# One core, eight batches of attention and a feed-forward: the statistics of the next input moved ahead of the reciprocal of the softmax sums, with every engine's order drawn up anew

## The diff under test

`ratio` keeps only the reciprocal; its product becomes a function of its own, `ratio_whole`, that may stand elsewhere. On VectorE, `x_stats(b + 1)`, the statistics of the next batch's input, stood behind slot 2; it now stands ahead of slot 0 and of the reciprocal, and slot 0 behind both. The orders of all engines are new around that. No operation is added or taken away, and `FULL` has other numbers but as many. Of the new orders this is the stretch around the turn and the end of the last batch on VectorE; the rest moves single calls by one to some slots.

```diff
@@ VectorE
                     e.reciprocal(srec[:], ssum[:, b % 2]).then_inc(ratioed, 1)
+
+            def ratio_whole(b):
+                if here(b):
                     e.wait_ge(ratioed, 2 * b + 1)
                     e.tensor_tensor(sone[:], ssum[:, b % 2], srec[:], ALU.mult).then_inc(ratioed, 1)
...
-                slot(0), ratio(b - 1), slot(1)
-                slot(2), x_stats(b + 1), f1_last(b - 2, 6), slot(3), f1_last(b - 2, 7)
+                x_stats(b + 1), ratio(b - 1), ratio_whole(b - 1), slot(0), slot(1)
+                slot(2), f1_last(b - 2, 6), slot(3), f1_last(b - 2, 7)
                 slot(4), slot(5)
-                slot(6), slot(7), project(b - 1, 0)
-                slot(8), slot(9), y_stats(b - 1, HALVES[0])
+                slot(6), slot(7)
+                slot(8), project(b - 1, 0), slot(9), y_stats(b - 1, HALVES[0])
...
@@ VectorE, last batch
-            ratio(b - 1), slot(0), slot(1)
+            slot(0), ratio(b - 1), ratio_whole(b - 1), slot(1), f1_last(b - 2, 6)
...
-            slot(60), slot(61), ratio_half(1), f1_last(b - 1, 6), y_half(0), f1_last(b - 1, 7), gate_half(1, 0)
-            project(b, 1), y_stats(b, HALVES[1]), gate_half(2, 0), gate_half(3, 0)
-            norm(1, 1, y, y, b, HALVES[1]), add(1, y, b, HALVES[1]), sum_stats(b, HALVES[1])
-            norm(2, 1, y, xb[:, b % XB], b, HALVES[1]), y_half(1), gate_half(1, 1), slot(62), gate_half(2, 1)
-            gate_half(3, 1), y2_stats(b - 1, HALVES[0]), f1_half(0, 0), y2_stats(b - 1, HALVES[1]), slot(63)
+            slot(60), slot(61), ratio_half(1), f1_last(b - 1, 6), y_half(0), f1_last(b - 1, 7), project(b, 1)
+            y_stats(b, HALVES[1]), norm(1, 1, y, y, b, HALVES[1]), gate_half(1, 0), add(1, y, b, HALVES[1])
+            sum_stats(b, HALVES[1]), gate_half(2, 0), norm(2, 1, y, xb[:, b % XB], b, HALVES[1])
+            gate_half(3, 0), slot(62), slot(63), y_half(1), y2_stats(b - 1, HALVES[0]), gate_half(1, 1)
...
@@ TensorE
-                slot(0), f1(b - 2, 6), f1(b - 2, 7), slot(1)
-                slot(2), o_t(b - 1, 0), o_t(b - 1, 1), slot(3)
-                slot(4), slot(5), project(b - 1, 0), project(b - 1, 1)
+                slot(0), f1(b - 2, 7), slot(1)
+                slot(2), slot(3), o_t(b - 1, 0), o_t(b - 1, 1)
+                slot(4), slot(5), project(b - 1, 0)
...
-                slot(60), slot(61)
-                slot(62), f1(b - 1, 5), slot(63)
+                slot(60), slot(61), f1(b - 1, 5)
+                slot(62), f1(b - 1, 6), slot(63)
...
@@ ScalarE
-                f1(b - 2, 4), slot(0), f1(b - 2, 5), slot(1)
-                slot(2), f1(b - 2, 6), slot(3)
-                slot(4), f1(b - 2, 7), o_t(b - 1, 0), o_t(b - 1, 1), slot(5)
+                f1(b - 2, 5), slot(0), slot(1), f1(b - 2, 6)
+                slot(2), slot(3), f1(b - 2, 7)
+                slot(4), o_t(b - 1, 0), o_t(b - 1, 1), slot(5)
```

More of the change, by code:

```diff
@@ L19 @@
 PAIRS = 32
-IDLE, FULL = (25, 6, 4), (22, 23, 29, 31, 34, 36, 37, 40, 43, 44, 67, 70, 74, 86, 87, 91, 93, 95, 98, 100, 101,
-                           104, 107, 108, 110, 111, 113, 116, 118, 123, 127)
+IDLE, FULL = (25, 6, 4), (20, 29, 32, 35, 38, 41, 43, 45, 68, 70, 71, 72, 74, 84, 90, 93, 96, 97, 99, 102, 105,
+                           107, 109, 111, 112, 113, 115, 120, 123, 126, 127)
 NS = 5
@@ new lines, in tensor @@
+                slot(6), project(b - 1, 1), slot(7), project(b - 1, 2)
+                slot(8), slot(9), project(b - 1, 3)
+                slot(10), slot(11), f2(b - 2, 0, 0)
+                slot(12), slot(13), f2(b - 2, 0, 1)
+                slot(14), f2(b - 2, 1, 0), slot(15)
+                slot(16), f2(b - 2, 1, 1), slot(17)
+                slot(18), slot(19), f2(b - 2, 2, 0), x_t(b + 1, 0), x_t(b + 1, 1)
+                slot(20), slot(21)
+                slot(22), f2(b - 2, 2, 1), slot(23)
@@ new lines, in tensor @@
+                slot(24), f2(b - 2, 3, 0), slot(25), y_t(b - 1, 0)
+                slot(26), slot(27), f2(b - 2, 3, 1)
+                slot(28), y_t(b - 1, 1), q_k(b + 1, 0), slot(29)
+                slot(30), slot(31), q_k(b + 1, 2)
+                slot(32), gate(b - 1), slot(33)
+                slot(34), q_k(b + 1, 1), slot(35), gate_t(b - 1)
+                slot(36), slot(37), value(b + 1, 0), value(b + 1, 1)
+                slot(38), slot(39)
+                slot(40), q_k(b + 1, 3), slot(41)
@@ L455, in tensor @@
+                slot(42), value(b + 1, 2), slot(43)
+                slot(44), value(b + 1, 3), slot(45)
+                slot(46), masked_t(b - 1), slot(47), f1(b - 1, 0)
                 slot(48), f1(b - 1, 1), slot(49)
-                slot(50), slot(51), f1(b - 1, 2)
-                slot(52), slot(53), f1(b - 1, 3)
-                slot(54), slot(55)
+                slot(50), f1(b - 1, 2), slot(51)
+                slot(52), slot(53)
+                slot(54), slot(55), f1(b - 1, 3)
                 slot(56), slot(57)
@@ L472, in more_banks @@
                     banks.append(ps[i])
[L475 to L505, removed]
@@ L506, in tensor @@
-            slot(62), project(b, 3), f2(b - 1, 0, 1), f2(b - 1, 1, 0), f2(b - 1, 1, 1), f2(b - 1, 2, 0)
-            f2(b - 1, 2, 1), f2(b - 1, 3, 0), y_half(1), f2(b - 1, 3, 1), masked_t_half(0), slot(63)
-            gate_half(1), f1_half(0, 0), gate_t_half(1), f1_half(0, 1), f1_half(0, 2), f1_half(0, 3)
+            slot(0), f1(b - 2, 7), slot(1), o_t(b - 1, 0)
+            slot(2), o_t(b - 1, 1), slot(3)
+            slot(4), slot(5), project(b - 1, 0)
+            slot(6), project(b - 1, 1), slot(7)
@@ new lines, in tensor @@
+            slot(8), project(b - 1, 2), project(b - 1, 3), f2(b - 2, 0, 0), slot(9)
+            slot(10), slot(11)
+            slot(12), slot(13), f2(b - 2, 0, 1)
+            slot(14), f2(b - 2, 1, 0), slot(15)
+            slot(16), slot(17), f2(b - 2, 1, 1)
+            slot(18), slot(19), f2(b - 2, 2, 0)
+            slot(20), slot(21), f2(b - 2, 2, 1)
+            slot(22), slot(23)
+            slot(24), slot(25), y_t(b - 1, 0)
+            slot(26), y_t(b - 1, 1), slot(27), f2(b - 2, 3, 0)
@@ new lines, in tensor @@
+            slot(28), slot(29), gate(b - 1)
+            slot(30), gate_t(b - 1), slot(31)
+            slot(32), f2(b - 2, 3, 1), slot(33)
+            slot(34), slot(35)
+            slot(36), o_half(0), project(b, 0), slot(37), project(b, 1), masked_t(b - 1)
+            slot(38), slot(39), f1(b - 1, 0)
+            slot(40), slot(41)
+            slot(42), slot(43), f1(b - 1, 1)
+            slot(44), slot(45), f1(b - 1, 2)
+            slot(46), slot(47)
+            slot(48), slot(49), f1(b - 1, 3)
@@ new lines, in tensor @@
+            slot(50), slot(51), f1(b - 1, 4)
+            slot(52), slot(53)
+            slot(54), slot(55), f1(b - 1, 5)
+            slot(56), slot(57)
+            slot(58), f1(b - 1, 6), slot(59), f1(b - 1, 7), f2(b - 1, 0, 0), more_banks(), y_half(0), o_half(1)
+            gate_half(0), project(b, 2), slot(60), slot(61), project(b, 3)
+            slot(62), gate_t_half(0), f2(b - 1, 0, 1), f2(b - 1, 1, 0), f2(b - 1, 1, 1), f2(b - 1, 2, 0)
+            f2(b - 1, 2, 1), f2(b - 1, 3, 0), y_half(1), f2(b - 1, 3, 1), masked_t_half(0), gate_half(1)
@@ L509, in tensor @@
+            f1_half(0, 0), gate_t_half(1), slot(63), f1_half(0, 1), f1_half(0, 2), f1_half(0, 3)
             masked_t_half(1), f1_half(1, 0), f1_half(1, 1), f1_half(1, 2), f2_last(0), f1_half(1, 3), f2_last(1)
@@ L663, in scalar @@
                 slot(16), slot(17)
[L664 to L672, removed]
+                slot(18), slot(19)
+                slot(20), f2(b - 2, 0), slot(21), x_t(b + 1, 0)
+                slot(22), x_t(b + 1, 1), slot(23)
+                slot(24), slot(25)
+                slot(26), slot(27)
+                slot(28), y_t(b - 1, 0), slot(29), f2(b - 2, 1)
+                slot(30), y_t(b - 1, 1), slot(31), q_k(b + 1, 0)
+                slot(32), slot(33)
+                slot(34), q_k(b + 1, 2), gate(b - 1), slot(35)
                 slot(36), q_k(b + 1, 1), logits(b - 1), slot(37)
-                slot(38), gate_exp(b - 1), slot(39), value(b + 1, 0)
-                slot(40), slot(41)
-                slot(42), q_k(b + 1, 3), slot(43)
+                slot(38), gate_exp(b - 1), slot(39)
+                slot(40), value(b + 1, 0), slot(41)
+                slot(42), slot(43), q_k(b + 1, 3)
                 slot(44), slot(45)
-                slot(46), masked_t(b - 1), value(b + 1, 1), slot(47)
+                slot(46), value(b + 1, 1), masked_t(b - 1), slot(47)
                 slot(48), f1(b - 1, 0), slot(49)
                 slot(50), slot(51)
[L681 to L686, removed]
+                slot(52), slot(53)
+                slot(54), f1(b - 1, 1), slot(55)
+                slot(56), slot(57)
+                slot(58), slot(59), f1(b - 1, 2)
+                slot(60), f1(b - 1, 3), slot(61)
+                slot(62), slot(63), f1(b - 1, 4)
             b = B - 1
```

(89 more changed lines are left out.)

19 lines of the change are left out of this document (10 added, 9 removed).

## What the kernel has to compute

```python
x_proj = (x @ w_in.T + b_in).reshape(b, l, h, -1)        # x here is layernorm(input)
q, k, v = jnp.split(x_proj, 3, axis=-1)
att = jnp.einsum('blhd,bmhd->blmh', q, k) * scale
att = jax.nn.softmax(att, axis=2)
opt = jnp.einsum('blmh,blhd->blhd', att, v).reshape(b, l, d)
a = opt @ w_out.T + b_out
x = x + layernorm(a)
logits = jnp.einsum('bsd,ed->bse', x, gate_W) + gate_b
top1 = jnp.argmax(jax.nn.softmax(logits, axis=-1), axis=-1)
base = jnp.einsum('bsd,fd->bsf', x, wi_W) + wi_b
for i in range(8):                                         # experts: a LoRA of rank 4 each
    lora = (x @ lora_A[i].T) @ lora_B[i].T
    out += (top1 == i) * (relu(base + lora) @ wo_W.T + wo_b)
x = x + layernorm(out)
```

## Baseline

| | before |
|---|---|
| time, median of three | 537.91 us |
| the profiled execution | 539.01 us, span 537.2 us |
| TensorE matmuls busy | 512.8 us, 95% |
| VectorE busy | 473.9 us, 88% |
| ScalarE busy | 453.8 us, 84% |
| GpSimd busy | 344.9 us, 64% |
| granted TensorE clock, mean | 0.997 of full speed |

### One profiled run, no edit

How to read it: one execution, slowest core, us unless ns; L and a number is a source line. 1 busy time by engine, 2 the same in 40 slices (tenths; PEclk the granted TensorE clock), 3 DMA queues, 4 the chain that set the end, 5 groups by cost and what they waited for, 6 DMA issues and landing times.

```text
span 537.2 us, 8929 instructions
## 1 busy us (share of the span) xinstructions
PE 512.8 (95%) x2752; PEld 410.2 (76%) x2752; DVE 473.9 (88%) x1005; ACT 453.8 (84%) x1238; POOL 344.9 (64%) x544
## 2 busy tenths in 40 slices
PE   8999989999999999999999999999999999999995
PEld 6746555688898769876897779876897777678995
DVE  4598999988999899998999899999999899995455
ACT  3599998999899998999899998999899988895230
POOL 5697047415973788539972798449971888497462
PEclk9999999999999999999999999999999999999998
DMA  6694353026220635036230625035310760210011
GB/s 215 205 224 131 95 142 78 2 51 168 53 82 2 157 80 156 2 78 158 60 99 1 163 74 157 1 97 138 80 39 6 177 171 1 65 54 1 1 40 40
DMA packets 22691, 47.63 MB, mean 89 GB/s; under 512 B 5266, under 2 KB 13586, under 8 KB 22004
## 3 DMA queue, kind: packets, MB, share of 16 engines
q1 hardware_dynamic: 21956, 45.95, 32.5%
q10 hardware_dynamic: 432, 0.59, 0.4%
q0 software_dynamic: 256, 0.52, 0.4%
HBM read 8.24 MB, written 4.19 MB: 23 GB/s over the span
## 4 chain that ended last, share of the span: by engine, by line
PE 42%; ACT 35%; DVE 9%; SPq 4%; issue 3%; POOL 3%; DMA 1%; POOLq 0%; ACTq 0%
ACT ps L523 26%; PE pu L199 20%; PE ps L227 8%; PE pu L283 4%; PE ps L199 3%; DVE nmax L735 3%; SPq L1199 3%; ACT qk L537 3%; PE pu L239 2%; PE ps L206 2%; DVE st L777 2%; ACT y L590 2%; DMA stack<-qk 1%; ACT vo L545 1%; POOL y L1029 1%
## 5 line engine op out<-in xcount | busy, mean ns | idle before, releaser
L523 ACT ACTIVATE ps<-ps,nmax 128x512 f32<-128x512 f32 x512 | 348.9, 721 | 19.2 <-DVE nmax L735 18.3
L735 DVE TENSOR_REDUCE nmax<-ps 128x1 f32<-128x512 f32 x512 | 322.3, 680 | 17.4 <-PE ps L227 16.8
L227 PE MATMUL ps<-stack 128*128 128x512 f32 x512 | 184.6, 418 | 3.9 <-ACT ps L523 3.2
L523 ACT ACTIVATION_READ_ACCUMULATOR ps<-ps,nmax 128x1 f32 x512 | 137.6, 269 | 0.0
L227 PEld LDWEIGHTS ps<-stack 128*128 128x128 f32 x512 | 93.5, 189 | 33.5 <-ACT ps L523 20.9
L199 PEld LDWEIGHTS pu<-wo_r,inter 128*128 128x128 f32 x696 | 88.3, 188 | 2.8
L199 PE MATMUL pu<-wo_r,inter 128*128 128x256 f32 x696 | 90.4, 282 | 0.0
L199 PE MATMUL pu<-yT,wi_r 128*128 128x512 f32 x336 | 87.4, 395 | 0.4 <-ACT xn L590 0.4
L199 PEld LDWEIGHTS pu<-yT,wi_r 128*128 128x128 f32 x336 | 63.1, 189 | 14.1 <-ACT xn L590 0.7
L206 PE MATMUL ps<-ones_r 128*128 128x512 f32 x132 | 55.3, 461 | 6.2 <-ACT ps L523 5.1
L206 PEld LDWEIGHTS ps<-ones_r 128*128 128x128 f32 x132 | 25.9, 199 | 32.4 <-ACT ps L523 26.2
(11 more groups left out here) (154 smaller groups left out, 701.5 us busy)
## 6 DMA issues: line engine op xcount, KB each, us to landing
stack<-qk SPq DMA_DIRECT2D x256, 128.0 KB, 2.5
xb<-in_x SPq DMA_DIRECT2D x7, 512.0 KB, 3.7
out_y<-xb SPq DMA_DIRECT2D x7, 512.0 KB, 3.6
xb<-in_wo SPq DMA_DIRECT2D x1, 1024.0 KB, 7.8
vo<-in_wi SPq DMA_DIRECT2D x2, 512.0 KB, 7.0
oT<-in_wqk ACTq DMA_DIRECT2D x1, 512.0 KB, 4.9
xb<-in_x SPq DMA_DIRECT2D x4, 128.0 KB, 4.8
stack<-qk SPq DMA_DIRECT2D x8, 64.0 KB, 2.5
```

The lines of the kernel that those rows point to most:

```text
L227: e.matmul(ps[i % NS][:], st[:, 1 - p, c, t * 128:(t + 1) * 128], st[:, 2, c, :], start=True, stop=True).then_inc(scored, 1)
L523: e.activation(ps[i % NS][:], ps[i % NS][:], ACT.Exp, bias=nmax[:, i % 8:i % 8 + 1], accum_out=ssum[:, b % 2, t, h:h + 1]).then_inc(exped, 1)
L735: e.tensor_reduce(nmax[:, i % 8:i % 8 + 1], ps[i % NS][:], AX_X, ALU.max, negate=True).then_inc(maxed, 1)
```

## Forecast, written ahead of the run

All engines are nearly full between turns, TensorE resting 1.3 us in 62, so only waits at the turn can go. About 1.3 us won there less 0.3 us for start and end: 537.9 - 1.0 = 536.9 us, range 533.6 to 540.4 us.

## Measured

About level: a run takes 0.26% less time than it did.

The kernel after takes 536.20 us, median of 8 runs (535.71 to 537.59), the kernel before 537.84 us on the same chip (537.70 to 538.23). The ratio is 0.9974, with a 95% interval of 0.9965 to 0.9983: faster by 0.26%, 1.6 us by the medians. The profiled execution took 535.71 us, with a span of 533.9 us and a mean granted clock of 0.994.

The account below looks back on a forecast made before the run.

Parts of the forecast that it names:

- That the turn is where the order makes the engines wait: Between turns all engines are nearly full; time can be won only where the order makes TensorE wait, at the turn.
- The bound of little more than 1.3 us per batch: In 62 us between turns TensorE rests 1.3 us; no operation goes away, so little more can be won per batch.
- What the turn could give: At four or five full turns, 0.4 us of ScalarE's transpose waits won, 0.1 us lost: 0.3 us net, about 1.3 us.
- The 0.1 us of loss: At each such turn, 0.1 us lost because the product comes later behind the statistics.
- The lead: VectorE's little lead over the last exponential at the turn; under 1.77 us, product, scaled V and transposes come later.
- The product's 1.72 us: At the turn VectorE spends 0.55 us on the reciprocal and 1.72 us on its product, 2.27 us without a maximum.
- The statistics ahead of the reciprocal: At the turn, 1.77 us of statistics move into VectorE's lead, so the maxima behind the product follow each other undisturbed.
- the very cost that the prediction set against the gain: Slot 0's maximum moves behind statistics, reciprocal and product: 4.04 us without a maximum against 2.27 before; ScalarE holds two ahead.
- The start and the end: Kernel's start and end are reshuffled with no clear sign; 0.3 us given back for them.
- within 0.2%: Outcome class for the whole kernel's time against before, where the 536.9 us forecast lay; chance 0.30.
- The strongest way to the other side: No VectorE lead, product 1.1 us later, TensorE waits unfilled at six turns: about 543 us, say 541.5 with other moves.

## Review

### Why the prediction came near, and which of its steps failed

**The main cause.** The kernel went from 537.84 to 536.20 us, and what it gained is that ScalarE no longer waits at the turn from one batch to the next. It does 56.1 us of work per batch in both kernels and is idle for 2.9 us away from the turn in both; at the turn it was idle for 0.73 us before and for 0 us after, and the period of a batch fell from 59.78 to 58.97 us. The 0.73 us were two waits for transposes. The first, 0.39 us, hung on the product of the softmax sums and their reciprocal, by which V is scaled: it took VectorE 1.72 us, though it needs 0.23 us by itself, because it was held until a GpSimd subtraction was over, and ended 0.08 us behind it. The second, 0.33 us, hung on a low part of the feed-forward, the small remainder that VectorE takes from a matmul's result and by whose reading the PSUM bank of the second transposes becomes free; it stood behind the held product, two maxima and the next input's statistics (1.77 us).

What shows it are three runs. In the kernel before with the product alone moved two maxima later, it ended no sooner but the low part started sooner: the second wait went, ScalarE's idle time at the turn was 0.38 us and the period about 59.4 us. In the kernel before with the GpSimd subtraction moved behind the scaling of V, the product took 0.23 us and both waits were gone, with the statistics where they had been; there VectorE got a new wait of 1.14 us for GpSimd, and the period was 59.9 us. In the kernel after with the statistics put back behind the maximum of slot 2, the product was held for only 0.28 us, the wait for the second transposes came back with 0.37 us, and the period was 59.42 us.

**That the turn is where the order makes the engines wait** was right: in a full period of the middle, ScalarE's idle time outside it did not change (2.89 and 2.86 us). The bound of little more than 1.3 us per batch, TensorE's rest in 62 us, held as well: 0.81 us came.

**What the turn could give** was mis-sized. The prediction took 0.4 us of transposes' waits, less 0.1 us for a later product, as the gain per batch, 0.3 us in all. Measured are 0.73 us of ScalarE's waits and 0.81 us of period. It saw only the first of the two waits, and it did not see the second, 0.33 us, for the transposes behind the low part. The 0.1 us of loss had the wrong sign. The lead was indeed short: VectorE reached the statistics 0.73 us ahead of the end of the last exponential, and the reciprocal started 1.00 us behind that end, against 0.04 us before. But the product behind it was no longer held, and ended 1.78 us after the last exponential (310.52 against 308.74 us) where it had ended 2.34 us after it before (312.32 against 309.98 us).

**The product's 1.72 us** was taken as its cost: the prediction counted 2.27 us for reciprocal and product, and with the statistics 4.04 us without a maximum. This step failed: with the new order 2.34 us pass there without a maximum (308.10 to 310.44 us), against 2.28 us before. A product of two 128x64 tiles that takes 0.23 us at one turn, 0.94 us at another and 1.72 us at five is held, and the 2.40 us of subtraction beside it said by what. The Trainium skill, in "SBUF — State Buffer", section "SBUF: two separate sides", has VectorE and GpSimd share one port pair under an exclusive lock, which a VectorE operation with two SBUF inputs also needs against a GpSimd operation that reads SBUF; whoever starts first keeps it for the whole instruction. By that rule, the trace agrees: the product with two SBUF inputs ended 0.08 us behind the subtraction, the reciprocal with one took its 0.55 us beside it, and none of the maxima, which read PSUM, was stretched.

**The statistics ahead of the reciprocal** were expected to win in VectorE's lead over the last exponential. That is not enough by itself. With VectorE's new turn and all other orders of before, ScalarE waited for no transposes but 0.67 us for the first maximum behind the product, the very cost that the prediction set against the gain, and the period fell by only 0.13 us. The kernel took 539.88 us against 537.45 us; in its trace the time was lost in the first full period, from the reciprocal of the first turn to that of the second, which was 2.7 us longer than before. With everything new and only the statistics back, 0.45 us of the 0.81 us per period were gone. So the gain needs both. What the other orders bring can be read in the traces: the subtraction starts 1.40 us ahead of the reciprocal instead of 0.18 us, and 1.82 us with the statistics ahead of it, and two feed-forward copies on ScalarE (1.21 us) stand right behind the last exponential and cover the stretch without a maximum. Which single move among the new orders carries this was not tried.

**How dear that place is** shows in two more runs of the new kernel. With the product worked out seven times, 1.56 us longer, the period rose by 1.57 us and the kernel took 548.07 us. With the statistics behind the low parts instead, they stood ahead of a later maximum, ScalarE waited 0.75 us for it, the period was 59.7 to 59.9 us and the kernel took 540.13 us.

**The start and the end** were given 0.3 us of loss. In the traces the first full period lost 1.05 us (58.27 to 59.32 us) and the end behind the last reciprocal won 1.0 us (107.6 to 106.6 us). At the first turn ScalarE now waits 1.23 us for the first maximum behind the product, a wait that was not there before. It is not the whole cause of the loss: with the new orders and the statistics put back that wait is gone and the first full period is still 59.23 us. The rest was not tried.

**The luck in the number.** The four periods between won 3.7 us in the traces (the last of them 1.25 us, in part because the last batch has no statistics ahead of its reciprocal). The spans of the two traces differ by 3.3 us, the medians by only 1.6 us. The traced run of before was 1.2 us above its median and that of after 0.5 us below, and the first reciprocal, at 73.21 and 73.50 us in these two, stood anywhere from 71.48 to 73.50 us in the traces of all nine kernels that were run; with one trace of each it stays open how much was lost ahead of it. So the forecast of 536.9 us was near the 536.2 us measured partly because a gain per batch nearly three times too small stood against losses elsewhere that were too small as well; and "within 0.2%" was narrowly passed, by 0.26%.

**The strongest way to the other side** was a VectorE without lead, a product 1.1 us later and 1.1 us of waiting for transposes at six turns. Added up from 537.9 us that is 544.5 us and not the 543 us that the prediction gives. The late reciprocal came, 1.00 us behind the last exponential, but at the turns of the middle no wait with it, since the product needed 1.49 us less. With VectorE's turn alone in the kernel before, the reciprocal was as late (1.01 us), the product ended 2.34 us behind the last exponential as it had before, and ScalarE waited for a maximum and for no transposes.

### What to carry to other kernels

Before costing an instruction from its row, compare its shortest and its longest duration, and look at what GpSimd does when it is long: a VectorE operation of 0.23 us that reads two SBUF tiles and ends just behind a 2.4 us GpSimd operation is a wait that the profile counts as busy. Where several engines are nearly full, take the engine whose work is the same in both kernels, and split its idle time by stretch; here that told where each of nine kernels lost time in a batch. It did not give the whole time: two kernels with a shorter period than before, by 0.37 and 0.13 us, took 0.5 and 2.4 us longer, as they lost more at the first turns or at the end. A move between full engines is worth what it does to the one wait that ends last there, and the same move of the product gained 0.4 us of period in one order and lost 1.1 us in another.

### What the runs showed of the hardware that was not expected

- A VectorE product of 128x64 fp32 from two SBUF tiles took 0.21 to 0.23 us alone, and 0.94 us or 1.72 us when it started 1.54 us or 0.76 us into a GpSimd subtraction of 2.40 us; it ended 0.08 to 0.09 us behind it each time.
- The reciprocal of the same 128x64 elements takes 0.52 to 0.55 us, more than twice the product, with or without the subtraction beside it.
- Exponentials in an unbroken row are recorded longer one after the other, from 0.66 us behind a wait up to 0.88 us at the turn shown, while they still follow each other at 0.66 us: the records overlap, and here a long one was a sign of no wait and not of a slow engine.
